# Two of a group's 20 score blocks leave ScalarE: copied by VectorE, squared by GpSimd

## The edit

Blocks 10 (the first half of tile 2, 4 heads x 256 columns) and 15 (the first half of tile 3, 4 heads x 128 columns) are no longer squared by ScalarE. VectorE copies them from PSUM to SBUF, which frees the slot, and GpSimd multiplies them with themselves in place; their masks wait for GpSimd. The split of a projection moves from behind block 9 to behind block 7. The sum steps of TensorE and the queue of VectorE get another order, and GpSimd takes the power of the norm ahead of the two blocks of the norm's group.

```diff
@@ -214,7 +214,7 @@
         parts_out, rows_in = ([sem(f"{n}{k}") for k in range(2)] for n in ("parts_out", "rows_in"))
         ones_set = sem("ones_set")
         x_scanned, before_done = sem("x_scanned"), sem("before_done")
-        scores_ready, squared, probs_ready = (sem(n) for n in ("scores_ready", "squared", "probs_ready"))
+        scores_ready, squared, copied, pool_squared, probs_ready = (sem(n) for n in ("scores_ready", "squared", "copied", "pool_squared", "probs_ready"))
         probs_used, sums_read = ([sem(f"{n}{a}") for a in range(HALVES)] for n in ("probs_used", "sums_read"))
         weight_done, strips_done = sem("weight_done"), sem("strips_done")
         y_moved, last_moved = [sem(f"y_moved{n}") for n in range(2)], sem("last_moved")
@@ -232,7 +232,9 @@
         N_GROUPS = NB * GROUPS
         n_heads_of = lambda m: HPG if BLOCKS[m][2] == ALL else HPG // 2
 
-        squared_to = lambda g, m: N_BLOCKS * g + m + 1
+        SHARED = (10, 15)
+        squared_to = lambda g, m: (N_BLOCKS - len(SHARED)) * g + sum(n not in SHARED for n in range(m + 1))
+        pool_squared_to = lambda g, m: len(SHARED) * g + sum(n in SHARED for n in range(m + 1))
         MASKED = [m for m, (i, a, _) in enumerate(BLOCKS) if a == tile(i) * P // BANK]
         masked_to = lambda g, m: len(MASKED) * g + sum(n <= m for n in MASKED)
 
@@ -250,7 +252,7 @@
         PROJECTIONS = [("parts", 0), ("parts", 1), ("values", 0), ("values", 1), ("parts", 2), ("parts", 3), ("values", 2), ("values", 3),
                        ("before", 0)]
         NORM_GROUP = GROUPS - 1
-        PARTS_AT, OUT_AT, TURN_AT = 9, 1, 18
+        PARTS_AT, OUT_AT, TURN_AT = 7, 1, 18
 
 
 
@@ -268,6 +270,12 @@
         place_of = {user: n for n, user in enumerate(USERS)}
         slot_of = lambda *user: slots[place_of[user] % len(slots)]
 
+        def wait_squared(engine, g, m):
+            if m in SHARED:
+                engine.wait_ge(pool_squared, pool_squared_to(g, m))
+            else:
+                engine.wait_ge(squared, squared_to(g, m))
+
         def slot_free(pe, *user):
 
             n = place_of[user] - len(slots)
@@ -275,7 +283,11 @@
                 return
             kind, which = USERS[n]
             if kind == "block":
-                pe.wait_ge(squared, squared_to(*divmod(which, N_BLOCKS)))
+                at_g, m = divmod(which, N_BLOCKS)
+                if m in SHARED:
+                    pe.wait_ge(copied, pool_squared_to(at_g, m))
+                else:
+                    pe.wait_ge(squared, squared_to(at_g, m))
             elif kind == "parts":
                 pe.wait_ge(split, which + 1)
             else:
@@ -443,7 +455,9 @@
                 if last in MASKED:
                     pe.wait_ge(probs_ready, masked_to(g, last))
                 else:
-                    pe.wait_ge(squared, squared_to(g, last))
+                    for m in range(last + 1):
+                        if BLOCKS[m][0:2] == (i, a) and (m == last or (m in SHARED) != (last in SHARED)):
+                            wait_squared(pe, g, m)
                 from_, to = from_of(i, a), halves[a].stop
                 for h in range(HPG):
                     mm = nc.tensor.matmul(sums[STRIP * h:STRIP * h + STRIP, from_:to], v_strips[:, j, HPG * gi + h, :],
@@ -454,33 +468,33 @@
             def group(g):
                 at(g, score, 0)
                 at(g - 1, add_step, 5, 1)
-                at(g - 1, add_step, 6, 0)
                 at(g, score, 1)
                 at(g, score, 2)
                 at(g, score, 3)
                 at(g - 1, add_step, 6, 1)
+                at(g - 1, add_step, 6, 0)
                 at(g, score, 4)
                 at(g, score, 5)
                 at(g - 1, add_step, 7, 1)
                 at(g, score, 6)
                 at(g, score, 7)
-                at(g, add_step, 0, 0)
                 at(g, score, 8)
                 at(g, score, 9)
+                at(g, add_step, 0, 1)
+                at(g, add_step, 0, 0)
                 at(g, score, 10)
-                at(g, add_step, 0, 1)
                 at(g, score, 11)
+                at(g, score, 12)
+                at(g, add_step, 1, 1)
+                at(g, add_step, 2, 1)
+                at(g, score, 13)
+                at(g, score, 14)
                 at(g, add_step, 2, 0)
-                at(g, add_step, 1, 1)
-                at(g, score, 12)
-                at(g, score, 13)
-                at(g, add_step, 2, 1)
-                at(g, score, 14)
                 at(g, score, 15)
+                at(g, score, 16)
                 at(g, add_step, 3, 1)
-                at(g, score, 16)
+                at(g, score, 17)
                 at(g, add_step, 4, 0)
-                at(g, score, 17)
                 at(g, score, 18)
                 at(g, score, 19)
                 at(g, add_step, 4, 1)
@@ -512,7 +526,8 @@
 
             for g in range(N_GROUPS):
                 for m in range(N_BLOCKS):
-                    square(g, m)
+                    if m not in SHARED:
+                        square(g, m)
                     for kind, which in jobs_after(g, m):
                         if kind == "parts":
                             act.wait_ge(projected, len(PROJECTIONS) + which - N_PARTS + 1)
@@ -612,9 +627,14 @@
                 dve.wait_ge(weight_done, done + 1)
                 nc.vector.tensor_tensor(tile_n(num), tile_n(num), weight[:, :], ALU.mult).then_inc(weight_done, 1)
 
+            def copy_scores(g, m):
+                dve.wait_ge(scores_ready, N_BLOCKS * g + m + 1)
+                buffer_free(dve, g, BLOCKS[m][0])
+                nc.vector.tensor_copy(probs_of(m), scores_of(g, m)).then_inc(copied, 1)
+
             def mask(g, m):
 
-                dve.wait_ge(squared, squared_to(g, m))
+                wait_squared(dve, g, m)
                 diag = probs_of(m)[:, :, 0:P]
                 nc.vector.scalar_tensor_tensor(diag, diag, 1.0, causal[:, None, :].to_broadcast([P, n_heads_of(m), P]), ALU.add,
                                                ALU.mult).then_inc(probs_ready, 1)
@@ -646,31 +666,33 @@
                     normalise_rows(nc, dve, rec, b, rows_of, rows_of, here).then_inc(rec["x1_done"], 1)
 
             def group(g):
-                at(g - 1, sums_out, 0)
-                at(g, norm_step, "sum")
                 at(g - 1, mask, 19)
                 at(g, mask, 0)
+                at(g, norm_step, "sum")
                 at(g, mask, 1)
+                at(g, norm_step, "statistics")
+                at(g, norm_step, "moments")
+                at(g - 1, sums_out, 1)
+                at(g - 1, sums_out, 0)
+                at(g, divide, 0)
+                at(g, divide, 1)
                 at(g, mask, 4)
-                at(g, norm_step, "statistics")
+                at(g, split_low)
                 at(g, mask, 5)
                 at(g, mask, 6)
-                at(g - 1, sums_out, 1)
-                at(g, norm_step, "moments")
-                at(g, divide, 0)
+                at(g, copy_scores, 10)
                 at(g, own_step)
                 at(g, mask, 9)
-                at(g, split_low)
+                at(g, norm_step, "normalise")
                 at(g, mask, 10)
+                at(g, copy_scores, 15)
+                at(g, mask, 13)
+                at(g, divide, 2)
+                at(g, mask, 14)
+                at(g, mask, 15)
+                at(g, divide, 3)
+                at(g, mask, 18)
                 at(g - 1, next_values)
-                at(g, norm_step, "normalise")
-                at(g, mask, 13)
-                at(g, divide, 1)
-                at(g, mask, 14)
-                at(g, divide, 2)
-                at(g, mask, 15)
-                at(g, mask, 18)
-                at(g, divide, 3)
 
             for g in range(N_GROUPS + 1):
                 group(g)
@@ -690,8 +712,13 @@
             padding = v_strips[:, 0:(T - OUT_T) // P, :, HD:2 * HD]
             nc.gpsimd.tensor_scalar(padding, padding, keep["real"][:, 0:1], None, ALU.mult).then_inc(strips_ready, 1)
             pool.wait_ge(const, CONSTS)
-            for b in range(NB - 1):
-                one_over_deviation(nc, pool, rec, b, slice(0, NT))
+            for g in range(N_GROUPS):
+                b, gi = divmod(g, GROUPS)
+                for n, m in enumerate(SHARED):
+                    if n == 0 and b >= 1 and gi == NORM_GROUP:
+                        one_over_deviation(nc, pool, rec, b - 1, slice(0, NT))
+                    pool.wait_ge(copied, pool_squared_to(g, m))
+                    nc.gpsimd.tensor_tensor(probs_of(m), probs_of(m), probs_of(m), ALU.mult).then_inc(pool_squared, 1)
```

## The program it belongs to

```
q, k = x @ Wq.T, x @ Wk.T            # 16 heads x 16 features
v    = x @ Wv.T                      # 16 heads x 8
phi(x) = [1, x/2, x_i*x_i/(4*sqrt 2), x_i*x_j/4 (i<j)]
y_t  = phi(q_t) . cumsum(phi(k) v)_t / (phi(q_t) . cumsum(phi(k))_t + 1e-12)
x    = layernorm(x + y @ Wo.T)
... a gated recurrence, four RWKV layers, a feed-forward, each with its layernorm
```

## Where the time went without the edit

| | |
|---|---|
| time, median of 3 runs | 600.3 us (599.68 to 601.06) |
| the profiled execution's own time | 599.56 us |
| its span, slowest core | 597.7 us (cores 583.2 to 597.7) |
| TensorE (PE) busy | 522.1 us, 87% |
| ScalarE (ACT) busy | 449.1 us, 75% |
| VectorE (DVE) busy | 391.4 us, 65% |
| GpSimd (POOL) busy | 138.4 us, 23% |

### Profiler output for the unedited kernel

The page is one execution under the profiler, slowest core; times in us unless marked ns, Lnnn a source line. Parts: engine busy times, 40 slices in busy tenths (PEclk is TensorE's granted clock), DMA queues, the critical chain, the costliest instruction groups (busy, mean ns, idle before and its releaser), DMA issues. The chain is left out here.

```text
span 597.7 us, 10526 instructions; the slowest of 8 cores (583.2 to 597.7 us)
## 1 busy us (share of the span) xinstructions
PE 522.1 (87%) x3496; PEld 281.0 (47%) x3496; DVE 391.4 (65%) x985; ACT 449.1 (75%) x743; POOL 138.4 (23%) x175
## 2 busy tenths in 40 slices
PE   2956999999999999999999999974799899895865
PEld 1622333333343333343334334442678788774654
DVE  1511444455768546775466659975799999988466
ACT  1444999999989999989999932452589888884545
POOL 8000000000001000010000101923566566555234
PEclk9957999999999999999999989985799999997679
DMA  7899987758776788778771146000000000000000
GB/s 181 213 138 235 197 177 158 150 125 184 167 161 135 127 174 188 166 98 179 115 156 26 20 99 196 2 0 1 1 1 2 1 2 2 2 2 0 0 2 18
DMA packets 22263, 56.75 MB, mean 95 GB/s; under 512 B 6209, under 2 KB 8642, under 8 KB 21954
## 3 DMA queue, kind: packets, MB, share of 16 engines
q1 hardware_dynamic: 22178, 56.03, 45.5%
q10 hardware_dynamic: 32, 0.07, 0.1%
HBM read 34.84 MB, written 17.04 MB: 87 GB/s over the span
## 5 line engine op out<-in xcount | busy, mean ns | idle before, releaser
L511 ACT ACTIVATE att_probs<-att_slot 128x1024 f32<-128x1024 f32 (+2 forms) x320 | 269.2, 997 | 22.3 <-PE att_slot L419 16.0
L619 DVE SCALAR_TENSOR_TENSOR att_probs<-att_probs,att_causal 128x256 f32<-128x256 f32 x192 | 96.3, 512 | 109.7 <-ACT att_probs L511 108.3
L449 PE MATMUL att_sums<-att_probs,att_v_strips 128*32 128x512 f32 (+3 forms) x1536 | 158.8, 502 | 0.9 <-issue 0.6
L419 PE MATMUL att_slot<-att_q_rows,att_k_rows 49*128 49x512 f32 (+3 forms) x768 | 130.7, 409 | 15.3 <-DMA att_k_rows<-parts 7.9
L419 PEld LDWEIGHTS att_slot<-att_q_rows,att_k_rows 49*128 49x128 f32 x768 | 63.6, 189 | 140.4 <-ACT att_probs L511 108.4
L120 POOL TENSOR_TENSOR rec_rstd<-rec_var_eps,rec_neg_half 128x8 f32<-128x8 f32 (+1 forms) x6 | 9.9, 1644 | 362.5 <-DVE rec_var_eps L113 362.5
L449 PEld LDWEIGHTS att_sums<-att_probs,att_v_strips 128*32 128x32 f32 x1536 | 33.8, 108 | 50.5 <-issue 42.3
L496 ACT ACTIVATE att_hi<-att_slot 128x1024 fp32r<-128x1024 f32 x16 | 16.4, 1025 | 26.3 <-PE att_slot L375 17.3
L1285 PE MATMUL mix_ring<-mix_c_xk,mix_from_ck 128*128 128x256 f32 x112 | 29.7, 411 | 6.6 <-DVE mix_c_xk L1594 6.6
L532 DVE SCALAR_TENSOR_TENSOR att_lo<-att_slot,att_hi 128x1024 fp32r<-128x1024 f32 x16 | 19.6, 1225 | 19.7 <-ACT att_hi L496 19.7
L593 DVE TENSOR_TENSOR y_strips<-att_sums,att_before 128x512 f32<-128x512 f32 x32 | 22.0, 686 | 11.2 <-PE att_sums L449 11.2
(11 more groups left out here) (238 smaller groups left out, 861.3 us busy)
## 6 DMA issues: line engine op xcount, KB each, us to landing
att_q_rows<-parts SPq DMA_DIRECT2D x96, 128.0 KB, 4.1
att_k_rows<-parts SPq DMA_DIRECT2D x96, 128.0 KB, 6.7
parts<-att_hi SPq DMA_DIRECT2D x16, 512.0 KB, 3.3
parts<-att_lo SPq DMA_DIRECT2D x16, 512.0 KB, 4.0
den<-in_xT SPq DMA_DIRECT2D x4, 512.0 KB, 9.9
rec_x_in_tok<-in_x SPq DMA_DIRECT2D x4, 512.0 KB, 5.9
num<-y_strips SPq DMA_DIRECT2D x63, 32.0 KB
den<-y_strips SPq DMA_DIRECT2D x63, 32.0 KB
```

What stands on the lines that cost most here:

```text
L419: mm = nc.tensor.matmul(slot[:, to:to + queries.stop - queries.start], k_rows[gi % 2][rows, h, keys], q_rows[gi % 2][rows, h, queries], st ...
L449: mm = nc.tensor.matmul(sums[STRIP * h:STRIP * h + STRIP, from_:to], v_strips[:, j, HPG * gi + h, :], probs[i % RING][:, h, from_ - lo_:to ...
L511: nc.scalar.activation(probs_of(m), scores_of(g, m), ACT.Square).then_inc(squared, 1)
L619: nc.vector.scalar_tensor_tensor(diag, diag, 1.0, causal[:, None, :].to_broadcast([P, n_heads_of(m), P]), ALU.add, ALU.mult).then_inc(prob ...
```

## Timing with the edit

New time over old: 1.0096, so slower.

The changed kernel takes 605.2 us, median of 20 runs, against 599.63 us before, also 20 runs; the ratio is 1.0096 with a 95% interval of 1.0081 to 1.0112. It is slower by about 5.8 us. The profiled execution took 607.35 us, with a span of 605.2 us on core 4 (cores 588.9 to 605.2). Executions in which a die ran at a lower clock are left out of all ratios; of the six timings of the first experiment four were such, and so it was timed again.

What follows compares the result with a forecast made beforehand. TensorE was taken as the bound of the attention stage: 2 to 3 us of idle time plus 2.4 us from fewer changes of work, 4 to 5 us at best, less 1 us for VectorE, giving 596.8 us (590.5 to 601.5).

Steps and rivals of the forecast that it cites:

- the chain of copy and square: VectorE's copy, about 1.2 us, then GpSimd's square, about 2.8 us, fitting between score 10 and the sum step behind score 17.
- 1 us for VectorE standing in it: Deduction from the gain: VectorE stands still for the copy and square and does its masks later; 1 us.
- even distances: TensorE's sum steps start every 0.99 us (512 columns) or 0.57 us (256); pacing by squares would make the distances uneven.
- one change of work fewer: TensorE switches once less between scores and sums per group, first tile's halves standing together; 16 times 0.15 us, 2.4 us.
- The other half: TensorE's leftover idle time in the attention stage, 0.2 to 0.4 us in 30, given as 2 to 3 us over some 300.
- ScalarE's relief: Two of 20 squares taken from ScalarE, worth up to 1.6 us of a group, most of it off the path.
- The way to the other side: Late copy in groups with divisions and the norm, third score after waiting about 0.5 us; 604 us; slower overall 0.20.

Runs made afterwards that it cites:

- the first experiment: Against the changed kernel, ScalarE instead of GpSimd squares the copied block 10 in the three norm groups; 594.0 and 597.1 us, timed again at 599.73 us, ratio 0.9988 to before.

## Afterwards

### Why the prediction was wrong

It said 596.8 us (590.5 to 601.5) and faster; the kernel takes 605.2 us, slower by 0.96%. Groups are counted from 0 to 15; 7, 11 and 15 hold a layer norm. Point by point:

**The main cause: a VectorE instruction stood still while GpSimd squared.** The prediction priced the chain of copy and square at about 4 us, found that it fits ahead of the sum step that needs block 10, and took off 1 us for VectorE standing in it. The chain's length was about right: the copy takes 1.2 us, the square 2.3 us. The step that failed is the silent one, that VectorE does its other work beside GpSimd at the old price. In the groups with a layer norm the normalise, eight instructions, stands between the copy of block 10 and its mask. Its first instruction took 1.92 us instead of 0.34 us and ended right behind GpSimd's square; the eight took 3.72 us instead of 2.14 us, the mask came late, and TensorE was idle for 1.46 to 1.50 us, in each of the three groups on all eight cores. The square's own length was not what held the mask: in group 7 it had ended 1.8 us before the mask began. With that one square given to ScalarE in these three groups, and VectorE's queue unchanged, the normalise took 2.13 us again, TensorE's gap was gone, and the ratio to the kernel before went from 1.0096 to 0.9988 (interval 0.9968 to 1.0007), about 6.5 us. With the new order alone, all 20 blocks squared by ScalarE, groups 7 and 11 took 21.2 us (21.3 us before, 22.5 to 25.2 us with the change), so the order is not the cause.

The Trainium skill, on the page "SBUF — State Buffer", section "Who interferes with whom", states that VectorE and GpSimd share one pair of SBUF ports, that a VectorE instruction in a two-port mode (a `tensor_scalar` can be one) needs that pair, and that the later of the two "fully blocks". The trace agrees: the first normalise instruction of group 7 began 0.44 us behind the start of the square and lasted until 0.09 us after its end, and the seven others, behind it, took 0.33 us each. Which mode the instruction ran in, the trace does not show.

**The second part: the clock.** The prediction reckoned TensorE at full clock throughout, as it was before. Behind the idle stretch in a norm group the granted clock fell from 2.4 to 1.2 GHz for 3 to 14 us, on each of the eight cores at least once between 190 and 300 us. At the lower level the turn of the norm's output took 1.97 us instead of 1.09 us, and the group behind it up to 20.3 us instead of 17.4 us. The wait at full clock costs 0.7 us a norm group (22.5 against 21.7 us with the square on ScalarE, 19.8 against 19.1 us in the last), 2.2 us in all; the norm groups and the three others of the last batch together lost 5.4 us against the kernel with the square on ScalarE (67.0 + 52.1 against 62.5 + 51.2 us), so some 3 us of that came with the clock. This share is worked out from the lengths; no run took away the fall and left the wait. With that one square on ScalarE no core left full clock between 66 and 336 us.

**The same stop in group 12.** There VectorE adds up the core's own rows behind the copy of block 10. GpSimd's square, begun 0.16 us into that addition, took 2.87 us instead of 2.27 us, the mask begun inside the square 2.38 us instead of 0.68 us, and TensorE was idle for 1.15 us, on every core. The group took at least 17.4 us, against 16.5 us before and 16.8 us with the new order alone. This loss, of which the prediction had no term either, stayed when ScalarE took the square in the norm groups.

**The gain was there, but not as it was summed.** The prediction held TensorE for the bound, by its even distances, and gave 4 to 5 us at best, half of it from one change of work fewer at 0.15 us a group. (The other half was summed a little low: 0.2 to 0.4 us of idle time in 30 makes 2 to 4 us over 300 us, not 2 to 3.) Measured, each of groups 1 to 4 went from 18.5 to 17.6 us, 3.5 us in all; the order alone gives 0.25 us of a group, so that some 0.6 us is ScalarE's relief, which the prediction put mostly off the path. ScalarE did hold TensorE, but inside work that the profile shows as busy. Scores 1 to 3 of a group before, and below them the load of the third's weights:

```profile
120.61 1.31 PE L419 MATMUL att_slot<-att_q_rows,att_k_rows 49*128 49x512 f32 x6
121.85 1.06 PE L449 MATMUL att_sums<-att_probs,att_v_strips 128*32 128x512 f32 x8
```

```profile
121.42 0.19 PEld L419 LDWEIGHTS att_slot<-att_q_rows,att_k_rows 49*128 49x128 f32 x2 [0.51 <-ACT att_probs L511]
```

The same scores in the changed kernel, and then with the new order alone:

```profile
99.62 1.08 PE L431 MATMUL att_slot<-att_q_rows,att_k_rows 49*128 49x512 f32 x6
100.63 1.28 PE L463 MATMUL att_sums<-att_probs,att_v_strips 128*32 128x512 f32 x16
```

```profile
102.85 0.73 PE L432 MATMUL att_slot<-att_q_rows,att_k_rows 49*128 49x512 f32 x4
103.77 0.50 PE L432 MATMUL att_slot<-att_q_rows,att_k_rows 49*128 49x512 f32 x2 [0.19 <-ACT att_probs L526]
104.20 1.28 PE L464 MATMUL att_sums<-att_probs,att_v_strips 128*32 128x512 f32 x16
```

Before, the three scores took 1.24 us from start to start, with no idle time shown and 0.51 us of waiting for a square in the load of the third's weights; after, they take 1.01 us. In the same order with all squares on ScalarE they take 1.35 us, so it is the relief that shortens them.

Later there was little or no such gain: groups 5, 6, 8, 9 and 10 together went from 92.5 to 91.1 us, and groups 13 and 14, in the last batch, from 33.3 to 33.7 us. With the main cause taken away the kernel is about level with the one before (0.9988), where the forecast was 3.5 us faster (596.8 against 600.3 us).

**The way to the other side** was named at 604 us: a copy late behind VectorE's longer queue, the third score after it waiting about 0.5 us in most groups. That the time came out near is luck, but the wait exists. In groups 13 and 14 the copy of block 10 began 0.88 us behind its score, and the third score waited 0.47 us; in the 14 other groups that copy began within 0.1 us. In groups 5, 6, 9 and 10, which also have divisions, TensorE waited 0.47 us as well, not for the copy but for VectorE's part of the split, which now stands behind two divisions, and with the new order alone it waited 0.5 us there too. One wait of each kind on core 4, in groups 5 and 13:

```profile
144.49 0.97 PE L431 MATMUL att_slot<-att_q_rows,att_k_rows 49*128 49x256 f32 x8 [0.47 <-DVE att_lo L547]
...
304.17 0.62 PE L431 MATMUL att_slot<-att_q_rows,att_k_rows 49*128 49x384 f32 x4 [0.45 <-DVE att_probs L633]
```

So VectorE's longer queue ate a good part of the later gain, but it did not turn the sign: groups 5, 6, 9 and 10 still took 18.15 us against 18.5 us before. What turned it was the late mask of block 10.

**What stays open.** The new order alone is 0.41% slower (interval 0.25 to 0.57%), about 2.4 us, though its groups 1 to 15 add up to only 0.4 us more than before (277.9 against 277.5 us). The rest, about 2 us, lies outside them or in which core is the slowest; the start up to the second group took 58.5 to 61.8 us from one profile to the next, too wide a scatter to place it. Open is also which idle stretch is followed by a fall of the clock: behind the 1.15 us in group 12 it fell on two of eight cores in the changed kernel, on one of eight without sharing in the norm groups, and on none in two profiles with the square on ScalarE.

### What to carry to other kernels

Work given to GpSimd is not free for VectorE: look at what VectorE has in its queue during GpSimd's instruction, since a VectorE instruction that GpSimd holds up also holds all that stands behind it. Move such work to groups, or to places in the queue, where nothing urgent follows. And a TensorE that the profile shows 99% busy can still be waiting, in the loads of its weights.

### What the runs showed of the hardware

- A VectorE `tensor_scalar` from SBUF to SBUF, 128x128, lasts 1.92 us instead of 0.34 us when it starts some 0.44 us into a GpSimd `tensor_tensor` in SBUF of 2.27 us: in all 24 cases, three groups on eight cores.
- A VectorE `scalar_tensor_tensor` with both inputs in SBUF and GpSimd's square can hold each other up in either direction. In group 12 the 1024-element square, begun 0.16 us into such an instruction, took 2.87 us instead of 2.27 us, and of the two masks behind that instruction, 2.98 us together, the first, begun inside the square, took 2.38 us instead of 0.68 us:

```profile
285.82 1.28 DVE L140 SCALAR_TENSOR_TENSOR stream<-den,rec_own,stream 128x1024 f32<-128x1024 f32 x1
287.01 2.98 DVE L639 SCALAR_TENSOR_TENSOR att_probs<-att_probs,att_causal 128x512 f32<-128x512 f32 x2
```

```profile
285.98 2.87 POOL L721 TENSOR_TENSOR att_probs<-att_probs 128x1024 f32<-128x1024 f32 x1 [17.72 <-DVE att_probs L633]
```

```profile
289.45 0.64 PE L463 MATMUL att_sums<-att_probs,att_v_strips 128*32 128x256 f32 x8 [1.15 <-DVE att_probs L639]
```

- Which of the two waits is not settled by a short head start alone. GpSimd's 512-element square, begun 0.16 us behind a mask, took 1.49 us in group 7 and the next mask 0.41 us; in group 12, begun 0.16 us behind the same mask, it took 1.15 us and the next mask 1.26 us.
- TensorE's clock fell to half behind idle stretches of only 1.46 and 1.15 us, on some occasions and not on others: behind the 1.46 us in group 7 on one core of eight, in group 11 on the seven others, and behind the 1.15 us in group 12 on two.
